# New keys gathered before their transpose and multiplied eight heads at a time, and weight remainders computed on VectorE

### What is the reference?

```python
# grouped attention: 32 query heads, 8 key heads (G = 4), D = 128
qs, ks, vs = jnp.split(u @ w_qkv.T, ...)
probs = softmax(where(causal, q.k * scale, min))
x = x + attn(probs, v).reshape(B, S, 4096) @ w_dense.T
...
# paged attention: HQ = 32, HK = 8, 16 pages of 32 cached keys a batch
q, k = rope(rmsnorm(x @ Wq.T)), rope(rmsnorm(x @ Wk.T)); v = x @ Wv.T
k_all = concatenate([k_cache[block_table], k], axis=1)   # 512 + 32 keys
v_all = concatenate([v_cache[block_table], v], axis=1)
scores = where(valid, einsum('bqhd,bkhd->bhqk', q, k_all) * SCALE, -1e30)
o = einsum('bhqk,bkhd->bqhd', softmax(scores), v_all)
out = o.reshape(B, S, 4096) @ Wo.T
```

### Which lines change?

In `gqa`, GpSimd's block is gone: VectorE computes the remainders of the weights, in pieces of one of four chunks that stand between its other work; ScalarE writes `wd_hi` in four pieces, takes the first half's exponential before the last projected tile, and VectorE normalises the first half before it adds output tile 0. The next stage's weights are loaded inside the last head. In `cached_attention` the new keys always stand behind the cached ones; ScalarE gathers the new keys' probabilities of four rows into one 128x128 tile, which one product turns; the row-group products of new values are done for all eight heads of a batch at its end, and ScalarE copies the batch's outputs (128x1024) in one instruction.

```diff
-                    sp.wait_ge(w_lo_ready, k + 1)
+                if last:
+                    sp.wait_ge(w_lo_ready, EC * HK)
+                    sp.dma_start(weights.raw[:, 0, :, 0:E], w_next[:, :, 0:E]).then_inc(w_next_in, 16)
+                    sp.wait_ge(wd_lo_ready, G * HK)
+                    sp.dma_start(weights.raw[:, 1, :, 0:E], w_next[:, :, E:2 * E]).then_inc(w_next_in, 16)
+                else:
+                    sp.wait_ge(w_lo_ready, EC * (k + 1))
                     sp.dma_start(w_raw[:, :, 0:E], w_qkv[:, :, bass.ds(q_col, E)]).then_inc(w_in, 16)
                     sp.dma_start(w_raw[:, :, E:5 * D], w_qkv[:, :, bass.ds(k_col, D)]).then_inc(w_in, 16)
-                    sp.wait_ge(wd_lo_ready, k + 1)
+                    sp.wait_ge(wd_lo_ready, G * (k + 1))
                     sp.dma_start(wd_raw[:, :, :], w_dense[:, bass.ds(d_row, G), :]).then_inc(wd_in, 16)
...
+            def split_next():
+                act.wait_ge(w_next_in, 16)
+                act.wait_ge(proj_done, VT + HK * QT)
+                nc.scalar.activation(w_hi[:, :, 0:E], w_raw[:, :, 0:E], ACT.Copy).then_inc(w_hi_ready, 1)
...
+                    if i == QT - 2:
+                        exponentials(k, 0)
+                if last:
+                    split_next()
+                else:
                     split_w(k + 1)
                 exponentials(k, 1)
...
-                nc.scalar.activation(wd_hi[:, :, :], wd_raw[:, :, :], ACT.Copy).then_inc(wd_hi_ready, 1)
+                for c in range(G):
+                    nc.scalar.activation(wd_hi[:, c, :], wd_raw[:, c, :], ACT.Copy).then_inc(wd_hi_ready, 1)
                 split_values(k, 1)
...
-        @block.gpsimd
-        def _(pool):
-            def split_lo(k):
-                pool.wait_ge(w_hi_ready, k + 1)
-                nc.gpsimd.tensor_tensor(w_lo[:, :, :], w_raw[:, :, :], w_hi[:, :, :].bitcast(F32), ALU.subtract).then_inc(w_lo_ready, 1)
-
-            split_lo(0)
-
-            def body(k, first, last):
-                if not last:
-                    split_lo(k + 1)
-                pool.wait_ge(wd_hi_ready, k + 1)
-                nc.gpsimd.tensor_tensor(wd_lo[:, :, :], wd_raw[:, :, :], wd_hi[:, :, :].bitcast(F32), ALU.subtract).then_inc(wd_lo_ready, 1)
-
-            heads(body, pool)
...
+            def split_w(k, c):
+
+                cols = slice(0, 5 * D if not isinstance(k, int) or k < HK else E)
+                if c == 0:
+                    v.wait_ge(w_hi_ready, k + 1)
+                v.tensor_tensor(w_lo[:, c, cols], w_raw[:, c, cols], w_hi[:, c, cols].bitcast(F32), ALU.subtract).then_inc(w_lo_ready, 1)
+
+            def split_wd(k):
+                for c in range(G):
+                    v.wait_ge(wd_hi_ready, G * k + c + 1)
+                    v.tensor_tensor(wd_lo[:, c, :], wd_raw[:, c, :], wd_hi[:, c, :].bitcast(F32), ALU.subtract).then_inc(wd_lo_ready, 1)
+
             def body(k, first, last):
-                add = (lambda i: None) if first else (lambda i: add_out(k - 1, i))
+                if first:
+                    centre(k, 0)
+                    normalise(k, 0, first)
+                    centre(k, 1)
+                    for c in range(2):
+                        split_w(1, c)
+                    normalise(k, 1, first)
+                    for c in range(2, EC):
+                        split_w(1, c)
+                    for hf in range(2):
+                        split_values(k, hf)
+                    return
+                add = lambda i: add_out(k - 1, i)
+                split_wd(k - 1)
                 centre(k, 0)
+                normalise(k, 0, first)
                 add(0)
-                normalise(k, 0, first)
+                centre(k, 1)
                 add(1)
+                split_w(k + 1, 0)
                 add(2)
-                centre(k, 1)
+                normalise(k, 1, first)
                 add(3)
                 split_values(k, 0)
-                normalise(k, 1, first)
-                for i in range(EC, OT):
-                    add(i)
+                add(4)
+                split_w(k + 1, 1)
+                split_w(k + 1, 2)
+                add(5)
+                split_w(k + 1, 3)
+                add(6)
+                add(7)
+                if last:
+                    split_wd(k)
                 split_values(k, 1)
 
-
             v.memset(top[:, :, :], 0.0).then_inc(out_added, 2)
+            for c in range(EC):
+                split_w(0, c)
             heads(body, v)
...
-                if i == 0:
-                    pe.wait_ge(wd_lo_ready, k + 1)
...
                 for g in range(G):
+                    if i == 0:
+                        pe.wait_ge(wd_lo_ready, G * k + g + 1)
                     last_mm = three_pass(pe, p_proj[:, i % 2, :], wd_hi[:, g, to], wd_lo[:, g, to],
                                          o_hi[:, g, at], o_lo[:, g, at], g == 0, g == G - 1)
...
+        probs = sb("probs4", [P, 8, KEYS])
+        probs_n = sb("probs4_n", [P, 2, NEW, S])
...
-                    sp.dma_start(keys[slot][:, 0:NPP + 2:NPP + 1, :, :].rearrange("p n h s -> p n (h s)"), bc(mine[:, 0:KW], 1, [P, 2, KW])).then_inc(done, 16)
+                    sp.dma_start(keys[slot][:, NPP, :, :].rearrange("p h s -> p (h s)"), mine[:, 0:KW]).then_inc(done, 16)
...
+            def gather_new(m, i):
+
+                if i % NEW == NEW - 1:
+                    q = i // NEW
+                    n = m * QUADS + q
+                    act.wait_ge(probs_ready, m * RB + i + 1)
+                    if not (isinstance(n, int) and n < 2):
+                        act.wait_ge(new_turned, n - 1)
+                    nc.scalar.activation(probs_n[:, q % 2, :, :], probs[:, q % 2 * NEW:(q % 2 + 1) * NEW, CACHE:KEYS],
+                                         ACT.Copy).then_inc(new_gathered, 1)
...
             def take_turned_new(m, q):
                 n = m * QUADS + q
                 act.wait_ge(new_turned, n + 1)
                 if not (isinstance(n, int) and n < 2):
-                    act.wait_ge(new_done, n - 1)
-                nc.scalar.activation(probs_nt[:, q % 2, :], p_val[:, 0, P:2 * P], ACT.Copy).then_inc(new_taken, 1)
-
-            def take_values(m, q):
-                n, slot, half = m * QUADS + q, q // 2, q % 2
-                act.wait_ge(new_done, n + 1)
-                if half == 0 and not (isinstance(m, int) and m == 0):
+                    act.wait_ge(new_done, 2 * m + q // 2)
+                nc.scalar.activation(probs_nt[:, q % 2, :], p_val[:, 0, (2 + q % 2) * P:(3 + q % 2) * P], ACT.Copy).then_inc(new_taken, 1)
+
+            def take_values(m, slot):
+                act.wait_ge(new_done, 2 * m + slot + 1)
+                if not (isinstance(m, int) and m == 0):
                     act.wait_ge(out_stored[slot], 32 * m)
-                nc.scalar.activation(half_heads(outs, slot, half).rearrange("p (h n) -> p h n", h=NEW), p_val[:, :, 0:P],
-                                     ACT.Copy).then_inc(out_ready, 1)
+                nc.scalar.activation(outs[:, slot, :].rearrange("p (f h n) -> p f h n", f=2, h=NEW),
+                                     p_val[:, :, 0:2 * P].rearrange("p h (f n) -> p f h n", f=2), ACT.Copy).then_inc(out_ready, 1)
 
             def late(m, i):
...
             def later(m, i):
-                if i % NEW == NEW - 1:
-                    take_values(m, i // NEW)
+                if i % HK == HK - 1:
+                    take_values(m, i // HK)
 
             def body(m, first):
                 for i in range(RB):
                     split_hi(m, i)
                     step_of(m, i - 4, first, late)
                     step_of(m, i - 2, first, exponent)
+                    step_of(m, i - 3, first, gather_new)
...
                 for n in range(4):
-                    at = i % 2 * S + n * P
-                    mm = pe.transpose(p_turn[:, n, :], probs_of(i)[:, at:at + P], ident)
+                    mm = pe.transpose(p_turn[:, n, :], probs[:, i % 8, n * P:(n + 1) * P], ident)
                 mm.then_inc(turned, 1)
                 if i % NEW == NEW - 1:
 
-                    for a in range(2):
-                        mm = pe.matmul(p_val[2 * a * S:2 * (a + 1) * S, 0, P:2 * P], probs[:, (i // 2 - 1 + a) % 4, CACHE:CACHE + 2 * S], ident,
-                                       start=False, stop=True, skip_group_check=True)
-                    mm.then_inc(new_turned, 1)
+                    pe.wait_ge(new_gathered, m * QUADS + i // NEW + 1)
+                    half = i // NEW % 2
+                    pe.matmul(p_val[:, 0, (2 + half) * P:(3 + half) * P], probs_n[:, i // NEW % 2, :, :].rearrange("p h s -> p (h s)"), ident,
+                              start=False, stop=True, skip_group_check=True).then_inc(new_turned, 1)
 
             def values(m, i):
                 r = m * RB + i
...
                     pe.wait_ge(vals_gathered[slot], VALS * m + VALS)
                     pe.wait_ge(v_new_in[slot], 16 * m + 16)
```

(89 more changed lines are left out.)

### What did one profiled run look like?

The page is one execution under the profiler, slowest core; times in us unless marked ns, Lnnn a source line. Parts: engine busy times, 40 slices in busy tenths (PEclk is TensorE's granted clock), DMA queues, the critical chain, the costliest instruction groups (busy, mean ns, idle before and its releaser), DMA issues. The chain is left out here.

```text
span 1791.8 us, 33957 instructions
## 1 busy us (share of the span) xinstructions
PE 1673.9 (93%) x10952; PEld 1418.3 (79%) x10952; DVE 1127.6 (63%) x2883; ACT 945.3 (53%) x2357; POOL 477.2 (27%) x388
## 2 busy tenths in 40 slices
PE   3895999999998899999968999999999999889999
PEld 3884777777776788888857999999999999767775
DVE  8305433443244647777757998999999989744442
ACT  3223222222322146666657888888888888622220
POOL 1012121212121225666531323322322322222210
PEclk9997999999999999999989999999999999999999
DMA  7521021101110234344568998899899899285401
GB/s 235 191 106 65 1 64 64 42 22 64 64 59 3 89 135 130 107 128 129 152 197 288 294 305 284 296 302 293 288 306 294 284 298 307 91 238 159 137 22 47
DMA packets 243355, 294.84 MB, mean 165 GB/s; under 512 B 18634, under 2 KB 186986, under 8 KB 243306
## 3 DMA queue, kind: packets, MB, share of 16 engines
q1 hardware_dynamic: 224874, 227.10, 39.1%
q0 software_dynamic: 18432, 67.12, 11.6%
HBM read 241.64 MB, written 50.41 MB: 163 GB/s over the span
## 5 line engine op out<-in xcount | busy, mean ns | idle before, releaser
L1479 PE MATMUL p_val<-probs_t,vals 128*128 128x128 f32 x2048 | 283.3, 282 | 0.8 <-ACT x_res L1347 0.6
L1479 PEld LDWEIGHTS p_val<-probs_t,vals 128*128 128x128 f32 x2048 | 250.0, 193 | 19.4 <-issue 12.3
L1409 DVE CUSTOM_DVE_ANT_0 probs<-p_score,mask 128x544 f32<-128x544 f32 x256 | 184.3, 720 | 49.0 <-issue 35.6
L1325 ACT ACTIVATE probs<-probs,low 128x544 f32<-128x544 f32 x256 | 190.9, 746 | 0.3
L1320 ACT ACTIVATE wo_hi<-keys 128x544 fp32r<-128x544 f32 x256 | 166.5, 651 | 35.6 <-PE p_score L452 34.3
L1397 DVE TENSOR_TENSOR wo_lo<-keys,wo_hi 128x544 fp32r<-128x544 f32 x256 | 183.2, 716 | 0.4 <-ACT wo_hi L1320 0.4
L450 PE MATMUL p_score<-wo_hi,q_hi 128*128 128x288 f32 (+1 forms) x512 | 171.7, 335 | 11.7 <-DVE wo_lo L1397 11.0
L1459 PE MATMUL p_turn<-cst,probs 128*128 128x128 f32 x1024 | 154.8, 274 | 9.3 <-ACT probs_t L1333 5.3
L450 PE MATMUL p_tile<-w_hi,y_hi 128*128 128x512 f32 x384 | 158.7, 413 | 4.6 <-PEq L463 2.4
L1418 DVE TENSOR_SCALAR probs<-probs,inverse 128x544 f32<-128x544 f32 x256 | 146.5, 572 | 9.2
L452 PE MATMUL p_tile<-w_hi,y_lo 128*128 128x512 f32 x384 | 152.2, 396 | 0.0
(11 more groups left out here) (204 smaller groups left out, 3711.2 us busy)
## 6 DMA issues: line engine op xcount, KB each, us to landing
keys<-in_k_pages SPq DMA_DIRECT2D x512, 128.0 KB, 4.3
qk_new<-stage SPq DMA_DIRECT2D x80, 256.0 KB, 2.3
x_res<-qk_new SPq DMA_DIRECT2D x32, 512.0 KB, 5.5
o_new<-x_res SPq DMA_DIRECT2D x32, 512.0 KB
w_raw<-in_w_vkq_t SPq DMA_DIRECT2D x12, 1024.0 KB, 5.5
w_raw<-in_w_qkv_t SPq DMA_DIRECT2D x10, 1024.0 KB, 8.4
toep<-kpad SPq DMA_DIRECT2D x32, 256.0 KB, 4.4
w_raw<-in_w_dense_t SPq DMA_DIRECT2D x8, 1024.0 KB, 5.4
```

The lines of the kernel that those rows point to most:

```text
L1325: nc.scalar.activation(probs_of(i), probs_of(i), ACT.Exp, bias=low[:, i % 4:i % 4 + 1], scale=-1.0, accum_out=total[:, i % 4:i % 4 + 1]).t ...
L1409: v.tensor_tensor_reduce(out=probs_of(i), in0=score_at(i % 2, slice(0, KEYS)), in1=mask[:, i // HK, S - i % 2 * S:S - i % 2 * S + KEYS], s ...
L1479: mm = pe.matmul(p_val[:, h, 0:P], vals[:, slot, c, k * D:(k + 1) * D], probs_t[:, i % 2, c, :], start=(c == 0), stop=False, skip_group_ch ...
```

### How fast was the old version?

| what | value |
|---|---|
| time, three runs | 1792.33 us (1790.35 to 1794.14) |
| profiled execution: its own time, span | 1793.76 us, 1791.8 us |
| granted TensorE clock, mean of the span | 0.976 |
| PE, DVE, ACT, POOL busy, whole span | 93%, 63%, 53%, 27% |
| 225 to 650 us (`gqa`): PE, DVE, ACT, POOL busy | 402.27, 187.56, 110.15, 74.99 us of 425 |
| 925 to 1545 us (`cached_attention`): PE, DVE, ACT busy | 606.36, 552.37, 537.61 us of 620 |
| turning the new keys' probabilities (L1464), 920 to 1540 us | 26.8 us on PE, 10.2 us of PEld idle ahead of it |
| products with the new values (L1486), same stretch | 31.0 us on PE, 488 records |
| copy of four rows' outputs (L1347), ACT | 583 ns each, 61 in that stretch |
| copy of turned new probabilities (L1340, 128x128), ACT | 269 ns each |

### Did it help?

The kernel now needs 3.5% less time.

The changed kernel takes 1728.64 us (1725.93 to 1731.65) against 1792.17 us of the kernel before on the same chip: ratio 0.9649, 95% interval 0.9639 to 0.966, or 63.5 us less. The forecast was 1761 us with a range down to 1743; the direction was right and the gain twice as large. The profiled execution's span is 1730.9 us (its own time is 1732.98 us, 4.3 us above the median), against 1791.8 us before.

What follows compares the result with a forecast made beforehand. The prediction took TensorE to bound both stages. Its terms, -14 us in the grouped attention and -19 +6 -7 +3 us in the paged attention, sum to -31 us: 1761 us, with a range of 1743 to 1778.

Steps and rivals of the forecast that it cites:

- the mechanism in the grouped attention: Grouped attention: beside GpSimd's remainder a 0.7 us VectorE multiplication takes 5.36 us, making additions late; TensorE waits 14.9 us.
- the term of 14 us for the grouped attention: Grouped attention: 14 of the 20.5 us for which TensorE stands still are counted as gained.
- the discount to 14: Grouped attention: of 20.5 us of TensorE's waits only 14 counted, while VectorE gets about 6 us more work a head.
- the paged attention: Paged attention: terms of -19 us for turning, +6 for the gather, -7 for new products, +3 for the long copy.
- turning the new keys in one product: Paged attention: of 0.58 us for turning, one full-width product keeps 0.28; 0.3 us saved 64 times, 19 us.
- waiting for ScalarE's gather: Paged attention: the gather comes right behind an exponential, about when TensorE wants it; 0.1 us of waiting, 6 us charged.
- the new values' products: Paged attention: 0.62 us twice a batch becomes about 1.0 us once; 32 times 0.24, 7 us saved.
- the longer copy: Paged attention: the 128x1024 output copy is about 0.5 us longer than the one delaying the values before; 3 us charged.
- the sign of being wrong: Paged attention: ScalarE holds TensorE 0.5 us at each gather (32 us) and long copy (16 us), giving about 1800 us.

### Why the prediction had the direction and half of the size

**The main cause.** Before, GpSimd wrote the remainder of a head's weights in one instruction of 5.7 us, and a VectorE instruction with two SBUF operands that met it stood until it ended (5.36 us in place of 0.69). VectorE's additions came late by that, and TensorE, with two PSUM buffers, stopped in every head. Cutting GpSimd's instructions (and ScalarE's copy ahead of the dense ones) into four pieces, with nothing else moved, took the kernel from 1792.69 to 1762.89 us, 29.8 of the 63.5 us. The new order of VectorE's and ScalarE's work (normalising ahead of the first addition, the exponential earlier) on top of that gave 1753.98 us. Moving the pieces to VectorE in this order, which the change is named for, gave 1752.61 us, a difference within the scatter of the runs. The new order with whole instructions on GpSimd gave only 1779.36 us, and VectorE making the remainders in the old order 1770.95 us, 8 us more than GpSimd's pieces there. So the long instruction is the main cause, the order the second, and in the new order it hardly matters which engine makes the pieces. The other large part, 19 us by the trace, came in the paged attention.

**Right: the mechanism in the grouped attention.** The prediction put the 5.36 us multiplication down to GpSimd's work beside it, and took TensorE's waits for the additions as its consequence. With GpSimd's instruction cut into pieces alone, the multiplication took 1.22 us and those waits fell from 14.9 to 6.0 us. Nine idle VectorE instructions a head (some 6.5 us together), with GpSimd out of the stage, cost 24.5 us (1777.12 against 1752.61 us), so lateness of VectorE is enough to cost TensorE that much. GpSimd did not have to be "gone" for the gain.

**Wrong: the term of 14 us for the grouped attention.** The prediction took TensorE to stand still there for two reasons only, 14.9 us for VectorE's additions and 5.6 us for GpSimd's remainder at the last head, and counted 14 of these 20.5 us as gained. The term measured 38 us with the changed grouped attention alone (1752.61 against 1790.86 us), and 42.7 us in the trace of the full change. Two things were missing in the 20.5 us, the first head and what a stop costs beyond its wait, and the discount to 14 was a third error.

First, the waits were read from 200 us on, and the first head lies before that. It has no output tiles of an earlier head for TensorE to work on meanwhile, so VectorE's stretched instructions stand fully in the way. TensorE's waits before, 110 to 620 us, are headed by a row that the prediction's window left out:

```profile
PE p_val L759 <- DVE probs_t L667: 19.0, 2, 15.5
```

VectorE's timeline before, in that head:

```profile
150.26 5.33 DVE L647 SCALAR_TENSOR_TENSOR probs<-probs,cst 128x512 f32<-128x512 f32 x1
...
161.61 4.95 DVE L662 TENSOR_TENSOR probs<-probs,total 128x512 f32<-128x512 f32 x1
```

TensorE's timeline before:

```profile
144.19 0.39 PE L452 MATMUL p_proj<-y_hi,w_lo 128*128 128x512 f32 x1
...
167.36 2.09 PE L759 MATMUL p_val<-probs_t,v_nat 32*128 32x128 f32 x32 [15.53 <-DVE probs_t L667]
169.38 0.80 PE L450 MATMUL p_proj<-y_hi,w_hi 128*128 128x512 f32 x1
```

and after:

```profile
143.96 0.39 PE L452 MATMUL p_proj<-y_hi,w_lo 128*128 128x512 f32 x1
...
157.27 2.09 PE L784 MATMUL p_val<-probs_t,v_nat 32*128 32x128 f32 x32 [9.26 <-DVE o_lo L667]
159.29 0.80 PE L450 MATMUL p_proj<-y_hi,w_hi 128*128 128x512 f32 x1
```

From the last projection of the first head to the first of the second it was 25.19 us and is 15.33: 9.9 us, and 8.9 of it is what the two stretched instructions took beyond 0.69 us each.

Second, a stop cost more than its wait. TensorE's timeline before, at a stop of 1.79 us:

```profile
498.84 0.39 PE L452 MATMUL p_proj<-o_hi,w_lo 128*128 128x512 f32 x1
501.02 0.50 PE L450 MATMUL p_proj<-o_hi,w_hi 128*128 128x512 f32 x1 [1.79 <-DVE x_res L672]
501.35 0.55 PE L451 MATMUL p_proj<-o_lo,w_hi 128*128 128x512 f32 x1
501.70 0.63 PE L452 MATMUL p_proj<-o_hi,w_lo 128*128 128x512 f32 x1
502.12 0.63 PE L450 MATMUL p_proj<-o_hi,w_hi 128*128 128x512 f32 x1
...
504.68 0.47 PE L450 MATMUL p_proj<-o_hi,w_hi 128*128 128x512 f32 x1
```

The next product starts 2.18 us after the last one instead of 0.23, so the stop costs 1.95 us, and for 3.7 us the products then run up to 0.43 us apart, at the lower clock level (the granted clock is 0.57 from 501 to 505 us). A head in which the clock fell like this took 58.56 us, one without the fall 57.01, and after the change every one takes 54.08: 2.93 us a head for the stops, of which the waits were 2.3, and 1.56 more where the clock fell. Put together, the 42.7 us are 10.7 up to the first output product (200.4 against 189.7 us), 17.6 for the stops of six full heads, 6.2 for the four of them in which the clock fell, and some 8 in the last head and behind it, where the wait of 5.6 us for GpSimd went to 0.5 us for VectorE.

Third, the discount from 20.5 to 14 us had no row behind it: of these waits 0.5 us were left.

**Near in sum by luck, wrong in its parts: the paged attention.** The prediction took 19 us off for turning the new keys in one product and charged 6 for waiting for ScalarE's gather; it took 7 off for the new values' products (its 32 times 0.24 us make 7.7) and charged 3 for the longer copy. That gave 17 us; the rows show about 0.6 us for each of 32 batches, 19 us. Turning the new keys was to bring 13 us of it. Its row fell from 2.65 to 2.31 us in the first half of a batch, near the estimate, but in the second half it went to 2.72 or 2.81; the trace shows VectorE building the next mask just ahead of it, and the probabilities, and with them ScalarE's gather, coming later. Together this is about 0.23 us a batch, 7 us. From the timeline after, in that row and just ahead of it:

```profile
1175.55 0.50 DVE L1424 TENSOR_SCALAR mask<-cst,len_f 128x544 f32<-128x544 f32 x1
...
1177.49 0.66 PE L1496 MATMUL p_turn<-cst,probs 128*128 128x128 f32 x4
1177.52 0.18 ACT L1350 ACTIVATION_READ_ACCUMULATOR probs<-probs,low 128x1 f32 x1
1177.61 0.29 ACT L1368 ACTIVATE probs_n<-probs 128x128 f32<-128x128 f32 x1
```

TensorE's next product there, the one that turns the new keys, starts at 1177.98 us, 0.08 us behind the end of the gather. The products were to bring 4 us with the longer copy paid for. Before, two rows with four products and the two behind them took 2 x (2.69 + 2.25) = 9.88 us a batch; after, 2.91 + 2.39 and two plain rows of 2.08 or 2.09, 9.47 us: 0.41 us a batch, 13 us. So one part came out 6 us too large and the other 9 us too small. These parts were read from the two traces; no run took one of them alone.

**Only in part: the sign of being wrong.** A kernel slower than before was to come if ScalarE, busy 87% of the time, held TensorE by 0.5 us at each gather and at each long copy. At every second gather the row was 0.4 or 0.5 us longer than at the others, though behind VectorE's mask, as above. The longest wait of TensorE's weight load for the long copy was 0.3 us, 7.9 us in 30.

### What carries over to other kernels?

Read the first and the last pass of a loop by themselves: work that hides behind other work in the middle passes can stand in the way there (9.9 us here), and a window that begins with the second pass misses it. Where VectorE shows an instruction several times its usual length, look for the GpSimd instruction that runs at that moment; cutting it into pieces with the order left alone (1762.89 us) did more here than moving it to VectorE (1770.95 us). Price a stop of TensorE by the period of the loop with and without it, not by the wait alone.

### What was unexpected in the hardware?

Only some VectorE instructions are held by GpSimd. Beside a GpSimd instruction at work, a subtraction, multiplication or masking with two SBUF operands stood until its end (5.36 us in place of 0.69), while the reduction, with one operand, took its usual 0.69 us (with GpSimd's pieces in the old order, at 150.82 us), and the remainders of the values, which read PSUM and SBUF, took 2.48 us for four (at 462.54 us before, with GpSimd at work from 462.10 to 466.73), as long as in the changed kernel with GpSimd out of the stage. The Trainium skill, in "SBUF — State Buffer", section "SBUF: two separate sides", says that a VectorE instruction with two SBUF inputs and a GpSimd instruction that reads SBUF share a pair of ports that one of them holds for its whole instruction; the traces agree, with the 5.36 us for whole instructions and 1.22 us for pieces.

One operand does not always save an instruction. In the stage behind the grouped attention a copy of 128x512 from SBUF to SBUF took 0.43 us at 607.05 us, before GpSimd began, and 1.50 us beside GpSimd's subtractions, which had begun at 607.55; VectorE's timeline before:

```profile
607.73 1.50 DVE L1038 CAST w_hi<-w_raw 128x512 fp32r<-128x512 f32 x1
```

Behind TensorE's stops of 1.8 us the granted clock fell to 1.2 GHz in some heads and not in others: in the kernel before, it was 0.57 in the 4 us behind four of the six stops and 1.00 behind the other two, each time after the same output products. Where it fell, products of 512 columns started 0.43 us apart in place of 0.23. In "TensorE: Matmul & The Clock Gate", section "Wait — 56ns, not 53.3ns?", the Trainium skill gives 426.7 ns and 215.7 ns for the two levels at this width; the trace's lower level agrees, and its upper level is slightly slower.
